# Gated delta-rule block: the order of steps on four engines changed

### What does this kernel compute?

```python
qkv = silu(conv4(x @ W_qkv))              # causal convolution of 4 taps
g = -exp(A_log) * softplus(a + dt_bias)   # summed within a chunk
decay = where(tril, exp(g[:, None] - g[None, :]), 0)
M = where(stril, (k_beta @ k.T) * decay, 0)
T = solve_triangular(I + M, I, lower=True)
# over the chunks of a sequence
attn = (q_i @ k_i.T) * dec_i
v_new = T @ v_beta - (T @ (k_beta * exp(g))) @ state
out = (q_i * exp(g_i)) @ state + attn @ v_new
state = state * exp(g_last) + (k_i * exp(g_last - g_i)).T @ v_new
y = (norm_w * rmsnorm(out) * silu(z)) @ W_out
```

### What was edited?

The lists of all four engines are replaced by others that hold the same steps. One extra wait is added ahead of ScalarE's third O, for a bank that the new order fills at another place, and the list of the very first half, which has no stage B, is formed by an expression that also works for the new position of decay.

```diff
--- before.py
+++ after.py
@@ -73,21 +73,21 @@
 
 ORDER = {
     "pe":
-        "Ba.0 P.k Bb.0 P.q Bc.0 Ba.1 R.0 R.1 Bb.1 Z.0 Bc.1 P.v0 Ba.2 S.q K.0 K.1 Bb.2 Z.1 Bc.2 KK.0 Ba.3 KK.1 KK.2 "
-        "Bb.3 KK.3 Bc.3 P.v1 Ba.4 V.0 V.1 Bb.4 V.2 Bc.4 Z.2 V.3 Ba.5 O.0 Bb.5 Z.3 Bc.5 O.1 Ba.6 Bb.6 X.1.0 Bc.6 "
-        "X.1.1 Ba.7 M.1.0 Y.0.1 Bb.7 X.2.0 M.1.1 Bc.7 Y.0.0 X.2.1 M.2.0 O.2 O.3 X.3.0 M.2.1 Y.1.1 X.3.1 M.3.0 Y.1.0 "
+        "Ba.0 P.k Bb.0 P.q Bc.0 Ba.1 R.0 Bb.1 R.1 Z.0 Bc.1 Ba.2 P.v0 Bb.2 S.q K.0 Z.1 K.1 Bc.2 KK.0 KK.1 Ba.3 KK.2 "
+        "Bb.3 KK.3 Bc.3 P.v1 Ba.4 V.0 Z.2 Bb.4 V.1 O.0 V.2 Bc.4 V.3 Ba.5 Bb.5 Z.3 Bc.5 O.1 Ba.6 Bb.6 Y.0.1 X.1.0 "
+        "Bc.6 X.1.1 Ba.7 M.1.0 Bb.7 X.2.0 M.1.1 Bc.7 Y.0.0 X.2.1 M.2.0 O.2 X.3.0 O.3 M.2.1 Y.1.1 X.3.1 M.3.0 Y.1.0 "
         "M.3.1",
     "act":
-        "gates Ba.0 P.k Bb.0 P.q conv.k Bc.0 Ba.1 R.0 R.1 Bb.1 Z.0 conv.q decay P.v0 Ba.2 K.0 K.1 Bb.2 conv.v0 Bc.1 "
-        "Z.1 Ba.3 KK.0 Bb.3 KK.1 Bc.2 P.v1 KK.2 Bc.3 conv.v1 Ba.4 V.0 V.1 Bb.4 V.2 Z.2 D V.3 Ba.5 Bc.4 Bb.5 KK.3 "
-        "O.0 Bc.5 Ba.6 Bb.6 X.1.0 O.1 Bc.6 Z.3 Ba.7 X.1.1 M.1.0 Bb.7 X.2.0 M.1.1 Bc.7 M.2.0 X.2.1 O.2 O.3 X.3.0 "
+        "gates Ba.0 P.k decay Bb.0 P.q conv.k Bc.0 Ba.1 R.0 Bb.1 R.1 Z.0 conv.q P.v0 Bc.1 Ba.2 Bb.2 K.0 Z.1 K.1 "
+        "Bc.2 KK.0 Bb.3 Ba.3 KK.1 P.v1 conv.v0 conv.v1 KK.2 Bc.3 Ba.4 V.0 Z.2 V.1 Bb.4 V.2 O.0 D Bc.4 V.3 Ba.5 Bb.5 "
+        "Z.3 O.1 Bc.5 KK.3 Ba.6 Bb.6 X.1.0 Bc.6 Ba.7 M.1.0 X.1.1 Bb.7 X.2.0 M.1.1 Bc.7 M.2.0 X.2.1 O.2 O.3 X.3.0 "
         "M.2.1 X.3.1 M.3.0 M.3.1",
     "dve":
-        "Ba.0 decay conv.k Bc.0 Ba.1 conv.q Be.0 Bc.1 norm_k Ba.2 conv.v0 cols Bc.2 KK.0 Ba.3 KK.1 S.q KK.2 KK.3 "
-        "Be.1 Be.2 Bc.3 conv.v1 Ba.4 D Bc.4 Ba.5 Be.3 Bc.5 Be.4 Ba.6 X.1.0 Bc.6 Ba.7 X.1.1 M.1.0 Be.5 X.2.0 Be.6 "
-        "Bc.7 M.1.1 Y.0.0 Y.0.1 Be.7 X.2.1 M.2.0 X.3.0 M.2.1 Y.1.1 X.3.1 Y.1.0",
+        "Ba.0 decay conv.k Bc.0 Ba.1 conv.q Bc.1 cols Be.0 Ba.2 norm_k conv.v0 Bc.2 KK.0 Ba.3 KK.1 KK.2 KK.3 Be.1 "
+        "Be.2 Bc.3 Ba.4 conv.v1 D Bc.4 Ba.5 S.q Be.3 Bc.5 Be.4 Ba.6 Be.5 X.1.0 Bc.6 X.1.1 Y.0.1 Ba.7 M.1.0 X.2.0 "
+        "Bc.7 M.1.1 Be.6 Y.0.0 X.2.1 Be.7 M.2.0 X.3.0 M.2.1 Y.1.1 X.3.1 Y.1.0",
     "pool":
-        "Bc.0 norm_k Bc.1 KK.0 Bc.2 zero.0 I.0 cols KK.1 KK.2 Bc.3 zero.1 Bc.4 I.1 KK.3 X.1.0 Bc.5 Bc.6 X.1.1 X.2.0 "
+        "Bc.0 norm_k Bc.1 Bc.2 KK.0 zero.0 I.0 Bc.3 I.1 KK.1 Bc.4 zero.1 KK.2 Bc.5 KK.3 cols X.1.0 X.1.1 Bc.6 X.2.0 "
         "Bc.7 X.2.1 X.3.0 X.3.1",
 }
 
@@ -125,7 +125,7 @@
         found = [s for s in half_order(engine) if (self.bb if s[0] in STAGE_B else self.a)]
         if not self.bb and engine in ("act", "dve"):
             first = [s for s in found if s[0] not in ("gates", "decay")]
-            at = first.index(("conv", "q")) + 1
+            at = max(i for i, s in enumerate(first) if s[:2] == ("conv", "q")) + 1
             return first[:at] + [s for s in found if s[0] in ("gates", "decay")] + first[at:]
         return found
 
@@ -1024,7 +1024,7 @@
                         ps, done = content(h, s)
                         i = s[1]
                         if i == 2:
-                            for f in h.latest([("Y", 0, 1)], own=s):
+                            for f in h.latest([("Y", 0, 0), ("Y", 0, 1)], own=s):
                                 act.wait_ge(full[h.bank(f)], h.nth(f))
                         nc.scalar.activation(onT[:, :, (i % 2) * 256:(i % 2) * 256 + 256],
                                              ps[:].rearrange("p (r n) -> p r n", r=RATIO), ACT.Copy,
```

### Where does the old version spend its time?

One profiled execution on the slowest core, in us unless ns is written; L12 is line 12 of the kernel. 1 busy time (PEld: TensorE's weight loads), 2 busy tenths in 40 slices (PEclk: granted clock), 3 DMA queues, 4 the chain that ended last, 5 costly groups with the idle time before them and its releaser, 6 DMA issues. The chain is left out here.

```text
span 3387.9 us, 66800 instructions
## 1 busy us (share of the span) xinstructions
PE 2814.3 (83%) x22030; PEld 1962.6 (58%) x22030; DVE 2355.1 (70%) x5182; ACT 1894.8 (56%) x4545; POOL 1225.0 (36%) x1544
## 2 busy tenths in 40 slices
PE   5578888888888888888888878888888888889999
PEld 4356665666665666666665656666666666654443
DVE  4577777777776777777777777777777777643222
ACT  1366666666665666666666666666666666531110
POOL 0243444444444444444444344444444444410000
PEclk6799999999999999999999999999999999978999
DMA  2221111222111222211121111221111221110000
GB/s 64 60 46 39 40 45 43 47 47 46 43 40 44 47 47 47 47 41 40 47 46 46 34 45 43 47 47 45 42 42 44 47 47 40 46 68 0 7 6 13
DMA packets 462796, 141.83 MB, mean 42 GB/s; under 512 B 360137, under 2 KB 443337, under 8 KB 457700
## 3 DMA queue, kind: packets, MB, share of 16 engines
q1 hardware_dynamic: 462436, 137.37, 17.0%
HBM read 92.48 MB, written 44.83 MB: 41 GB/s over the span
## 5 line engine op out<-in xcount | busy, mean ns | idle before, releaser
L730 PE MATMUL pp<-hT,wq 128*128 128x512 f32 x1024 | 480.0, 607 | 21.7 <-DVE XI L1255 14.5
L1327 POOL TENSOR_SCALAR ff<-oss,rq 128x2 f32<-128x2 f32 x256 | 104.9, 410 | 813.8 <-ACT t L1014 802.1
L1305 POOL TENSOR_TENSOR XI<-raw,XI 128x512 f16<-128x512 f32 x192 | 222.2, 1157 | 326.4 <-ACT XI L970 323.9
L730 PEld LDWEIGHTS pp<-hT,wq 128*128 128x128 f32 x1024 | 187.8, 193 | 230.6 <-issue 173.5
L907 ACT ACTIVATE raw<-pp 128x512 f32<-128x512 f32 x256 | 148.7, 593 | 269.3 <-PE pp L730 268.9
L827 PE MATMUL bk<-S,qk 128*128 128x256 f32 x512 | 175.7, 425 | 133.0 <-DVE S L1205 120.8
L761 PE MATMUL pp<-identity,stash 128*128 128x128 f32 x512 | 113.3, 381 | 179.0 <-ACT stash L912 179.0
L876 PE MATMUL pp<-onT,wo 128*128 128x512 f32 x512 | 251.5, 614 | 1.3 <-ACT onT L1029 0.9
L859 PE MATMUL pp<-wz,hT 128*128 128x256 f32 x1024 | 252.0, 390 | 0.0
L1066 DVE SCALAR_TENSOR_TENSOR qk<-raw,cw,qk 128x1024 f32<-128x1024 f32 x192 | 246.7, 1285 | 6.8
L1066 DVE SCALAR_TENSOR_TENSOR stash<-raw,cw,stash 128x1024 f32<-128x1024 f32 x192 | 246.7, 1285 | 6.9
(11 more groups left out here) (205 smaller groups left out, 6888.9 us busy)
## 6 DMA issues: line engine op xcount, KB each, us to landing
stash<-gate_rows SPq DMA_DIRECT2D x32, 1024.0 KB, 5.1
n_rows<-stash SPq DMA_DIRECT2D x128, 256.0 KB, 2.2
wq<-in_wqkv SPq DMA_DIRECT2D x32, 512.0 KB, 3.2
wz<-in_wz SPq DMA_DIRECT2D x32, 256.0 KB, 3.5
wo<-in_wo SPq DMA_DIRECT2D x32, 256.0 KB, 4.2
block_inverses<-WH SPq DMA_DIRECT2D x64, 128.0 KB, 1.8
NB<-n_rows SPq DMA_DIRECT2D x32, 128.0 KB, 3.0
Tw<-block_inverses SPq DMA_DIRECT2D x256, 16.0 KB, 2.8
```

Source lines behind the costliest of these rows:

```text
L730: last = mm(ps[:], wq[a][:, kt, co:co + HD], hT[:, kt, at:at + BLK], start=(kt == 0), stop=(kt == KT - 1))
L1305: g_.tensor_tensor(blocks(XI[l - 1], size, 0, 1, 0), XF[g].rearrange("p u (q e) -> p u q e", e=size), blocks(XI[l - 1], size, 0, 0, 0), AL ...
```

### How fast was the old version?

| | |
|---|---|
| median of 3 runs | 3385.26 us |
| profiled execution | 3389.68 us |
| its span on the core | 3387.9 us |
| TensorE (PE) busy | 2814.3 us, 83% |
| VectorE (DVE) busy | 2355.1 us, 70% |
| ScalarE (ACT) busy | 1894.8 us, 56% |
| GpSimd (POOL) busy | 1225.0 us, 36% |
| granted TensorE clock, mean | 0.937 |

### What was predicted before the run?

VectorE, almost without a gap from key scaling to the block inverse's end, was taken to set the pace; 0.8 + 1.8 less 1.2 leaves 1.4 us in each of 31 halves, 43 us: 3342 us, range 3302 to 3380.

### Did it help?

Run time stayed within half a per cent, down by 0.32%.

The changed kernel takes 3373.75 us (median; 3369.46 to 3377.08) against 3384.82 us before. The ratio is 0.9968, with a 95% interval from 0.9955 to 0.998: 11 us less, where 43 us less were forecast.

A forecast was written before the change was run, and what follows sets the result against it.

The forecast's parts named there:

- The front: Up to the value transposes: first value convolution starts about 0.9 us earlier, about 0.8 us of it kept a half.
- The output product's 1.8 us: Behind the inverse: output product moves ahead of the first solve product into partly waiting time, gaining 1.8 us a half.
- the discount of 1.2 us: Solve steps: 1.2 us a half, estimated, taken off the gain because less stands between the steps and their copies show.
- two of the forecast's terms, 0.8 and 0.6 us a half: Each half: 0.8 us from the earlier value convolution; 1.8 us from moving the output product, less 1.2 us for exposed copies.
- The other side: Solve: output product merely delays it, exposed copies add 0.8 us a half, giving 3410 us; chance of slower 0.12.

### Why was the forecast four times too large?

A half is one round of the kernel's middle stage: the recurrence and output of one head (stage B), between whose steps the projections and the block inverse of the next one (stage A) run. Its first product is that of the first chunk with the state, and its times are counted from there. The solve products are TensorE's steps in three levels that make the full inverse of the inverses of its blocks.

**The front gained what was said, and kept a third of it.** The forecast was that VectorE, by doing R of chunk 2 and the column factors ahead of its wait for GpSimd, would start the first value convolution 0.9 us earlier and keep 0.8 us of it up to the solve. On the median of 30 halves that convolution starts only 0.53 us earlier (24.37 us after the half's first product, against 24.90), which is R alone: the column factors had stood behind it, not ahead of it. Their third of a microsecond shows at the second value convolution, 0.81 us earlier, so that the 0.8 us came about in part by another way than was said. The value transposes come 0.82 us earlier in the half (47.51 against 48.33). TensorE's wait ahead of them, which ScalarE's activation behind that convolution ends, did not keep its length, as was said; it grew from 5.56 to 5.98 us. The inverse, which no longer has R of chunk 4 in front of it, ends 1.60 us earlier (54.29 against 55.89). The state of chunk 5 comes only 0.46 us earlier (55.35 against 55.81) and the first solve product 0.31 us. The step that failed is that this gain would pass through the steps behind the inverse unchanged. The new order puts the gate's product between the value transposes and the next product with the inverse, where TensorE, after standing still for 5.98 us, is granted half its clock: 3.61 us for what takes 1.89 us ten microseconds later. The state update of chunk 4 came late by it and VectorE waited 1.09 us, a wait that was not there before. With the old order of these steps put back this wait went. In the halves of that run in which TensorE kept its full clock at the product of chunk 1 with the state, the half then took 88.01 us, against 88.78 us in such halves of the changed kernel; but in 17 of 30 halves the clock was at half there, and those took 88.98 us.

**The output product's 1.8 us came back as waiting.** The forecast took the move of the output product from behind the first solve product to ahead of it for 1.8 us, less 1.2 us for copies that would show. Ahead of the solve product it cost next to nothing, as said (13.52 us from the state of chunk 5 to the solve product, against 13.49). But behind the solve product nothing was won: 19.93 us to the next half's first product before, 19.90 us after, while TensorE's busy time there fell from 19.52 to 18.17 us (all medians). The step that failed is the discount of 1.2 us, which should have been the full 1.8. The product had covered the copies between solve levels and GpSimd's work on chunk 7; without it TensorE waits, 1.34 us in a typical half, for a step that VectorE holds back behind the normalisation of chunk 7, and that waits for GpSimd. With the product alone put back to its old place, the stretch stayed at 19.88 us and the kernel took 3367.3 us instead of 3373.75, with overlapping intervals, where a real gain of 1.8 us in each of 31 halves would have taken it above 3400 us. So the steps on the other engines need those 19.9 us with the product and without it. That GpSimd's part of them is the longest is read from the waits and not shown: no run shortened it. With the normalisation moved behind the solve step, the wait passed to the next product, and the kernel took 3420.95 us.

This is the main cause of the missing gain: two of the forecast's terms, 0.8 and 0.6 us a half, measured 0.3 and 0.03 us. On the median a half is 0.41 us shorter (89.19 to 88.78), on the mean of the profiled executions 0.04 us, and two executions with the same lists in these halves differ by 0.19 us in the median.

**What gain there is comes in good part from a half that the forecast left out.** In the last half stage B runs alone. Before, its product with the state waited 2.42 us for VectorE, which held the state update back behind a normalisation that waited 3.85 us for GpSimd; with the new order these waits are 0.17 and 1.16 us. From that half's first product to the second layer norm it is 61.8 us at a mean granted clock of 0.86 before, and 52.8 us at 0.97 after; in every profile with the old order in this half it is 60.7 us or more, in every one with the new order 54.2 us or less. With the new order in this half alone the kernel took 3373.06 us, ratio 0.9964 (0.9952 to 0.9976), as much less as the whole change. With the new order in all halves but this one it took 3377.87 us, ratio 0.997 (0.9959 to 0.9981). The two gains, 13.4 and 8.6 us, exceed the 11 us of both together, and how they divide stays open between 4 and 13 us for the last half.

**The other side did not come about.** It was said that the output product might merely delay the solve and that exposed copies might add 0.8 us a half, 3410 us in all. The solve was not delayed, and the exposed waits took back the product's 1.8 us and no more.

Not told apart by any run is why four halves of the profiled execution after are 2 to 5 us longer than the rest. The two longest end in a wait of TensorE, 4.12 and 4.36 us, for which the trace names no cause, and the execution before has two such halves as well (4.33 and 4.10 us), so these do not come from the change. The other two look like this one: VectorE's normalisation of chunk 7 takes 1.58 us instead of 0.61, the wait in the third level is 2.35 us instead of 1.34, and TensorE's products right behind it are slower (1.04 us instead of 0.63). The rows of VectorE, then of TensorE:

```profile
1690.52 1.58 DVE L1226 SCALAR_TENSOR_TENSOR on<-o,ff,zs 128x128 f32<-128x128 f32 x2 [0.88 <-POOL ff L1333]
```

```profile
1692.75 0.41 PE L789 MATMUL tx<-Tw,N 128*128 128x64 f16 x8 [2.35 <-DVE Tw L1188]
...
1694.24 1.04 PE L814 MATMUL tb<-stash,XI 128*128 128x64 f16 x16
```

### What carries over to other kernels?

Work taken out of a stretch shortens it only by the part that nothing else was hiding behind: before counting it as a gain, find the chain of copies and small steps through the other engines that must then fit, and ask whether that chain alone fills the stretch. A wait that is removed in front of one step often stands in front of the next, so follow the operand to the engine that makes it. And where a loop's list of steps also serves a half-filled first or last round, read that round by itself, since it can carry as much of the difference as all the others.

### What was not expected of the hardware?

TensorE's clock made waits cost more than their length. With the normalisation of chunk 7 moved behind the solve step, a wait of 1.61 us stood in each half in place of one of 1.34 us. In 13 of 30 halves the clock stayed up behind it, and the stretch from the first solve product to the next half took 20.40 us, 0.5 us more than in the changed kernel. In 17 the clock fell (to a mean of 0.59 over 4.17 us in one of them), and the stretch took 22.03 us. The kernel as a whole lost 47 us. The same wait was followed by either level, so its length alone does not tell which. The two levels show in the changed kernel's gate product: 3.61 us at a granted clock of 0.50, 1.89 us at 1.00. By the Trainium skill ("TensorE: Matmul & The Clock Gate", Part 1: The HAM clock gate) the gate has these two positions only, half rate and full rate; the rows agree.

VectorE's normalisation step of 0.60 us a pair took 1.49 us where GpSimd's subtraction ran beside it; over the kernel the mean of one step rose from 404 to 502 ns, 51 us of busy time in all (233.9 less 183.1). The rise is in few of them: after the change 95 of the 512 steps took over 0.6 us, 50 before, and the other 417 took 0.36 us at most. All of the 95 overlap with a GpSimd step on a 128x512 tile. The timelines of VectorE and GpSimd after:

```profile
1579.63 0.60 DVE L1226 SCALAR_TENSOR_TENSOR on<-o,ff,zs 128x128 f32<-128x128 f32 x2
...
1583.46 1.49 DVE L1226 SCALAR_TENSOR_TENSOR on<-o,ff,zs 128x128 f32<-128x128 f32 x2
```

```profile
1583.38 1.16 POOL L1281 TENSOR_TENSOR N<-stash,N 128x512 f16<-128x512 f32 x1
```

The Trainium skill ("SBUF — State Buffer", Who interferes with whom) says that a VectorE instruction with two inputs in SBUF contends with a GpSimd instruction that reads SBUF, and that the later one is held up. The normalisation reads two SBUF tiles, GpSimd's step began 0.08 us sooner, and it is VectorE that was late: the rows agree, as far as GpSimd's spans, which are rough, can tell. In 63 of the 95 slow steps it is so; in the other 32 VectorE's start stands up to 0.05 us ahead of GpSimd's, so the order is not settled by them.
